# Two batches of queries and sums in one transfer, keys stored part by part, and a mask row packed into the keys where it is alike for all queries

## The chip, the cores and the metric

The kernel runs on one core of a Trainium2 chip, written in Bass: five engines with a program each (TensorE, VectorE, ScalarE, GpSimd, SyncE), which wait for each other by semaphores that the kernel sets and reads itself. The metric is the time of the device for one execution in microseconds (us); before the change its median is 3649.13 us of 3 runs (3645.09 to 3660.26).

## The reference

The model has four layers, each an attention and a feed-forward part, on x of 32 batches x 100 rows x 128 columns; the context has 32 x 1,444 rows. Only the first two attentions are touched, cross attentions of 16 heads of 8 columns with the 1,444 context rows as keys and values:

```python
# layer 0
scores = einsum('bhqd,bhkd->bhqk', q, k) / sqrt(8)
scores = where(mask, scores, -inf)          # mask (1, 1, 100, 1444), true = allowed
out = einsum('bhqk,bhkd->bhqd', softmax(scores), v)
# layer 1: biases on q, k, v; key_padding_mask (32, 1444), true = left out
attn = where(key_padding_mask[:, None, None, :], -inf, attn)
# inputs
_lenS2 = 1444 - randint(..., (32,), 0, 1444 // 4 + 1)
_validS2 = arange(1444)[None, :] < _lenS2[:, None]
mask_1x1xSxS2_bk0 = logical_not(broadcast_to(_validS2[0:1, None, None, :], (1, 1, 100, 1444)))
mask_BxS2_bk0     = logical_not(broadcast_to(_validS2, (32, 1444)))
```

So the first attention's mask is one row, the same for all 100 queries and all batches, and it allows only keys from `_lenS2[0]` on, of which there are at most 361, all among the last 420. The second attention's mask differs from batch to batch and leaves out late keys.

## The kernel before

`build` runs the layers one after the other. Each attention is `layernorm`, then `long_attention`: load the weights, `split_queries`, the keys' part, `normalize_heads`.

**Precision by parts.** Queries and keys are split into three bf16 parts each, and a score is the sum of six products of parts (`TERMS`, `K_PART`, `Q_PART`). For that the six terms are stacked on the partitions: rows 0 to 95 are 6 terms x 16 rows, row 96 (`R_MASK`) is 1.0 in the queries and zero or a mask bias in the keys, rows 97 to 102 carry the negated maximum of the row in three bf16 parts for each of two heads. One matmul of 97 rows gives the scores without the maxima, one of 103 rows the scores minus the maximum.

**Which keys.** The first attention tests on the chip whether the mask allows any of the first 1,024 keys (`count_allowed`: a mask load, a maximum for each query, a matmul that adds them up, a flag that all engines wait for). If not, only tiles 8 to 11 of 128 keys are treated (420 keys, `ncc` = 1, four tiles, the last of 36 keys); the trace shows this branch. The second attention treats all 1,444 (`ncc` = 3, twelve tiles).

**Project stage** (`project_context`). For each batch the context is loaded, keys and values are computed, keys are split into parts on ScalarE, VectorE and GpSimd, and both are stored to DRAM: keys as `k_dram[batch, row, part, key]`, a run of all three parts for a row (L489), values ready to load (L500). The six query terms go to `q_dram`.

**Loop** (`attend_loop`), set-up block first: rows 96 to 102 of every key buffer are loaded (L631), query buffers cleared by GpSimd (L644, L647), mask biases made. Then, for each batch m, SyncE loads keys by six DMAs (`load_keys`, 16 partitions each, eight runs for a partition), queries by two (`load_queries`, runs of 100 bf16), values by one. The first attention has four buffers of each, the second three.
- First product, in 8 x `ncc` pair steps a batch (`use_score1`, L779): two heads of 100 queries x up to 512 keys go to one of two double banks. VectorE takes the maximum of each row (`pair_max`). With a key mask that is one reduction over both heads (L864); with a query mask it is for each head an operation that adds `qm_bias` and takes the maximum, and a read of the result (L868).
- After the last pair of a batch VectorE runs `max_chain` (six small operations, L875 to L885). A matmul turns the maxima (L771, "the turn"), VectorE copies them out (L892), SyncE writes them by two DMAs into rows 97 to 102 of the queries (`max_to_rows`, L722).
- Second product (L791): a tile of 128 keys x 4 heads in each of four banks' turns, three banks in all. With a query mask a third matmul of 400 columns adds `qm_bias` (L795). ScalarE takes the exponential (L840), and TensorE multiplies with the values (L809, 32 instructions for a tile) into one bank for the batch. ScalarE copies that bank out (L846) and SyncE stores it (`store`, L727, runs of 100 float32).

**Order.** TensorE's order is written out: in each tile units 0 and 1 of the second product, one pair step, units 2 and 3, the values of the tile before, the remaining pair steps. `first_of` spreads 8 x `ncc` + 1 pair steps and turns over the tiles of a batch; `LEAD` says how many steps lie between the turn of a batch and its second product (3 in the first attention). SyncE's order in the first attention, for each batch b: store the sums of b - 1, wait until the values of b - 1 are done, load all of batch b + 3, then `max_to_rows(b + 1)`. In the second attention the loads are spread over the tiles: queries, mask and first keys at tile 0, the store at tile 1, values at tile 7, the maxima at tile 10.

## Time and profile before

| what | value |
|---|---|
| median of 3 runs (lowest to highest) | 3649.13 us (3645.09 to 3660.26) |
| profiled execution, its span | 3646.8 us, 3644.9 us |
| mean granted TensorE clock (share of 2.4 GHz) | 0.86 |
| TensorE busy | 2822.6 us, 77% |
| VectorE busy | 2235.1 us, 61% |
| ScalarE busy | 1618.2 us, 44% |
| GpSimd busy | 308.8 us, 8% |
| DMA moved | 347.40 MB in 231,390 packets, 127,835 of them under 512 B |

How to read it: the kernel is a row of stages with different limits, so these shares are averages. A stretch of the span tells more: how long each engine was busy in it, the granted clock and how full the 16 DMA engines were. A line of the order of time has start, length, engine, line of the code, operation, output and inputs, shapes and a count of merged instructions; in brackets stands how long the engine had been idle and what ended that. A matmul's length holds its way through the array, so starts tell the pace better than lengths.

### The profile page before, as it was taken

The numbers are of one execution on the slowest core, as the hardware profiler recorded it, in microseconds if no ns is written. First come the engines' busy times: TensorE is split into PE (matmuls) and PEld (weight loads), VectorE is DVE, ScalarE is ACT, GpSimd is POOL, SyncE is SP. The second block draws the span as 40 slices with busy tenths as digits, with TensorE's granted clock in tenths as the row PEclk, the third lists the DMA queues.
The fourth block names the chain that finished last, engine by engine and source line by source line (L and its number), as shares of the span: only waits on it lengthen the run. The fifth ranks groups of instructions, "written<-read, shape, count | busy, mean of one in ns | idle before, by whom it ended". The sixth has DMA issues, their size and how long they took to land. (4 is left out here: it accounts for less than half of the span.)

```text
span 3644.9 us, 81319 instructions
## 1 busy us (share of the span) xinstructions
PE 2822.6 (77%) x34148; PEld 1802.9 (49%) x34148; DVE 2235.1 (61%) x3906; ACT 1618.2 (44%) x3422; POOL 308.8 (8%) x236
## 2 busy tenths in 40 slices
PE   5589997616883899898989999676268569999867
PEld 3356664304550555555555555443156347765534
DVE  3377774595444777787878777235544239975433
ACT  2255554233540555565656555333224125533434
POOL 1300000001441000000000000000200004420100
PEclk7799998758995899999999999877678659988778
DMA  4845553003998475756667565000263013310000
GB/s 156 257 84 103 98 100 71 10 0 133 414 411 157 67 110 87 109 94 102 97 100 109 94 104 87 32 7 22 84 113 69 32 29 105 101 37 1 1 6 19
DMA packets 231390, 347.40 MB, mean 95 GB/s; under 512 B 127835, under 2 KB 169519, under 8 KB 226283
## 3 DMA queue, kind: packets, MB, share of 16 engines
q1 hardware_dynamic: 228466, 327.93, 40.5%
q10 hardware_dynamic: 2592, 14.75, 1.0%
q8 instruction: 244, 4.00, 0.5%
q14 instruction: 88, 0.72, 0.1%
HBM read 219.53 MB, written 122.16 MB: 94 GB/s over the span
## 5 line engine op out<-in xcount | busy, mean ns | idle before, releaser
L840 ACT ACTIVATE probs<-score 128x400 f32<-128x400 f32 (+1 forms) x2048 | 888.2, 504 | 719.5 <-PE score L791 518.2
L864 DVE TENSOR_REDUCE row_max<-score 100x2 f32<-100x1024 f32 (+1 forms) x768 | 859.4, 1158 | 266.3 <-PE score L779 265.4
L779 PE MATMUL score<-k_pack,q_blk 97*100 97x512 bf16 (+1 forms) x2048 | 616.9, 389 | 143.0 <-DMA q_blk<-q_split 80.2
L791 PE MATMUL score<-q_blk,k_pack 103*128 103x200 bf16 (+1 forms) x4096 | 603.0, 255 | 47.7 <-DMA q_blk<-max_rows 39.1
L791 PEld LDWEIGHTS score<-q_blk,k_pack 103*128 103x128 bf16 (+1 forms) x4096 | 358.0, 99 | 318.0 <-ACT probs L840 60.2
L809 PE MATMUL acc<-probs,v_ext 128*9 128x100 f32 x16384 | 467.1, 253 | 34.9 <-issue 33.7
L809 PEld LDWEIGHTS acc<-probs,v_ext 128*9 128x9 f32 x16384 | 334.2, 91 | 137.3 <-issue 127.7
L868 DVE CUSTOM_DVE_ANT_0 score<-score,qm_bias 100x420 f32<-100x420 f32 x512 | 290.3, 626 | 102.8 <-PE score L779 102.7
L779 PEld LDWEIGHTS score<-k_pack,q_blk 97*100 97x100 bf16 x2048 | 203.2, 129 | 289.6 <-issue 97.7
L1807 PE MATMUL kv<-w2kv,ctx 128*128 128x256 f32 (+1 forms) x768 | 196.6, 396 | 6.8 <-DMA ctx<-in_ctxT 5.4
L515 PE MATMUL kb<-ctx,wk 128*128 128x420 f32 (+1 forms) x256 | 121.3, 598 | 70.4 <-DMA ctx<-in_ctxT 70.2
L795 PE MATMUL score<-ident_b,qm_bias 100*128 100x400 bf16 (+1 forms) x512 | 171.3, 335 | 0.0
L1807 PEld LDWEIGHTS kv<-w2kv,ctx 128*128 128x128 f32 (+1 forms) x768 | 132.0, 185 | 36.7 <-issue 12.3
L1845 POOL TENSOR_TENSOR vals<-raw,total 128x512 f32<-128x512 f32 x96 | 101.6, 1058 | 512.4 <-DVE total L1870 512.4
L585 POOL TENSOR_TENSOR k_part<-k_rest,k_part 128x420 bf16<-128x420 f32 (+1 forms) x64 | 125.4, 1961 | 193.4 <-DVE k_part L559 193.4
L574 DVE SCALAR_TENSOR_TENSOR k_rest<-kb,bk,k_part 128x512 f32<-128x512 f32 (+1 forms) x96 | 63.7, 714 | 118.7 <-ACT k_part L539 118.4
L1456 POOL MEMSET q_blk<- 103x12800 bf16 x1 | 10.8, 10770 | 1479.3 <-POOLq L1379 1479.3
L524 PEld LDWEIGHTS vb<-wv,ctx 128*128 128x128 f32 (+1 forms) x1024 | 121.0, 184 | 29.9 <-issue 21.0
L524 PE MATMUL vb<-wv,ctx 128*128 128x128 f32 (+1 forms) x1024 | 133.8, 278 | 0.0
L205 ACT ACT_TABLE_LOAD x13 | 16.7, 1283 | 223.2 <-PEq L93 119.8
L1560 PE MATMUL score<-causal_b,ident_b 100*100 100x400 bf16 x128 | 48.8, 382 | 80.3 <-DMA q_blk<-q_split 79.4
L1836 ACT ACTIVATE keys<-keys 128x512 f32<-128x512 f32 x96 | 60.5, 630 | 111.2 <-DVE keys L1856 110.8
(304 smaller groups left out, 3672.6 us busy)
## 6 DMA issues: line engine op xcount, KB each, us to landing
k_pack<-k_split SPq DMA_DIRECT2D x192, 361.0 KB
v_ext<-v_ext SPq DMA_DIRECT2D x64, 864.0 KB, 10.1
ctx<-in_ctxT SPq DMA_DIRECT2D x64, 722.0 KB, 6.2
k_split<-k_part SPq DMA_DIRECT2D x32, 1083.0 KB, 13.2
k_pack<-k_split SPq DMA_DIRECT2D x192, 105.0 KB, 4.1
sums<-acc_sb SPq DMA_DIRECT2D x96, 200.0 KB, 3.4
v_ext<-v_ext SPq DMA_DIRECT2D x64, 288.0 KB, 4.2
k_split<-k_part SPq DMA_DIRECT2D x32, 315.0 KB, 4.3
```

The lines of the kernel that those rows point to most:

```text
L515: pe.matmul(kb[j % 4][:, 0:w], wk[:, :], ctx[n % 3][:, k * KC:k * KC + w], start=True, stop=True)\
L524: ins = pe.matmul(vb[j % 4][0:w, t * P:(t + 1) * P], ctx[n % 3][:, s:s + w], wv[:, :], start=True, stop=True)
L585: pool.tensor_tensor(parts[v][:, 2, :], rest[v][:, :], parts[v][:, 1, :], ALU.subtract).then_inc(k3_made, 1)
L779: ins = pe.matmul(banks[0:S, a, 0:w], q_blk[v][0:R_MASK + 1, p, a, :], k_pack[v][0:R_MASK + 1, p, k * KC:k * KC + w], start=True, stop=True)
L791: ins = pe.matmul(bank[0:w, 2 * S * pp:2 * S * (pp + 1)], k_pack[v][:, 2 * x + pp, t * KT:t * KT + w], q_blk[v][:, 2 * x + pp, :, :].rearr ...
L795: ins = pe.matmul(bank[0:w, 0:4 * S], qm_bias[:, t * KT:t * KT + w], ident_b[:, :, :].rearrange("q k c -> q (k c)"), start=False, stop=Tru ...
L809: ins = pe.matmul(acc[32 * g:32 * g + HD + 1, S * x:S * x + S], v_ext[v][0:w, t, 4 * x + g, :], probs[0:w, t % 2, x, g * S:(g + 1) * S], s ...
L840: act.activation(probs[0:w, t % 2, x, :], score2[unit % 3][0:w, 0:4 * S], ACT.Exp).then_inc(exps, 1)
L864: dve.tensor_reduce(row_max[:, :, p, k], banks[0:S, :, 0:w], AX.X, ALU.max).then_inc(score1_used, 1)
L868: ins = dve.tensor_tensor_reduce(s, s, qm_bias[:, k * KC:k * KC + w], 1.0, -3e38, ALU.add, ALU.max, row_max[:, a, p, k:k + 1])
L1807: ins = pe.matmul(kv[g][0:w, t, :, :], ctx[u][:, s:s + w], wkv[:, :], start=True, stop=True)
L1845: pool.tensor_tensor(vals[k][:, :, :, :], raw[k][:, :, :, :], wide(total[k]), ALU.mult).then_inc(vals_made, 1)
```

## The change

Five things, in both long attentions unless said otherwise:
- Keys go to DRAM part by part, `k_dram[batch, part, row, key]`. The store writes three runs for a row; a key load reads one run for a partition (8 x 420 or 8 x 1,444 bf16).
- Queries are kept for two batches in one buffer `q_pair` (three such buffers in the first attention, two in the second), loaded for even batches only, in runs of 200 bf16, with a semaphore of their own. Sums are kept for two batches and stored after odd ones.
- In the first attention the test is now `general_mask`: the flag is 0 if no early key is allowed and every late key is allowed for all queries or for none. Then the late branch gets no query mask: the bias of the mask's one row is made, written to DRAM and broadcast into row 96 of every key buffer in the set-up block. With that `pair_max` is the plain reduction and the mask matmul of the second product is left out.
- In the set-up block the wait for the rows stands ahead of the mask's load.
- In the first attention `LEAD` is 5, and SyncE's order is: store, wait, three key loads, `max_to_rows`, three key loads, queries, values.

The diff, cut to its core:

```diff
-            def attend(first_tile):
-                self.attend_keys(wk_t, wv_t, bk_t, q_parts, q_dram, sums, query_mask, key_mask, first_tile)
+            def attend(first_tile, query_mask, key_mask, allowed):
+                self.attend_keys(wk_t, wv_t, bk_t, q_parts, q_dram, sums, query_mask, key_mask, allowed, first_tile)
...
-                early = self.count_allowed(c, query_mask, LATE * KT)
-                with self.nc.If(early > 0):
-                    attend(0)
+                general = self.general_mask(c, query_mask, LATE * KT)
+                with self.nc.If(general > 0):
+                    attend(0, query_mask, None, 0)
                 with self.nc.Else():
-                    attend(LATE)
+                    attend(LATE, None, query_mask[0:1, :].to_broadcast([B, S2]), 1)
...
+            mask, some, ones = self.sb(c2, "mask", [S, S2], U8), self.sb(c2, "some", [S, 1]), self.sb(c2, "ones", [S, 1])
+            late, left, mixed = self.sb(c2, "late", [S, rest]), self.sb(c2, "left", [1, rest]), self.sb(c2, "mixed", [1, 2])
...
+                sp.dma_start(mask[:, :], query_mask).then_inc(mask_in, 16)
...
+                pe.wait_ge(reduced, 3)
+                pe.matmul(count[0:1, 0:1], some[:, :], ones[:, :], start=True, stop=True)
+                pe.matmul(totals[0:1, 0:rest], ones[:, :], late[:, :], start=True, stop=True).then_inc(counted, 1)
...
-                dve.tensor_reduce(some[:, :], mask[:, :], AX.X, ALU.max).then_inc(reduced, 1)
+                dve.tensor_reduce(some[:, :], mask[:, 0:width], AX.X, ALU.max).then_inc(reduced, 1)
+                dve.tensor_copy(late[:, :], mask[:, width:]).then_inc(reduced, 1)
                 dve.wait_ge(counted, 1)
-                dve.tensor_copy(flag[:, :], count[0:1, 0:1]).then_inc(flag_set, 1)
+                dve.tensor_scalar(left[:, :], totals[0:1, 0:rest], -1.0, float(S), ALU.mult, ALU.add).then_inc(stepped, 1)
+                dve.tensor_copy(mixed[:, 1:2], count[0:1, 0:1]).then_inc(stepped, 1)
+                dve.wait_ge(stepped, 2)
+                dve.tensor_tensor(left[:, :], left[:, :], totals[0:1, 0:rest], ALU.min).then_inc(stepped, 1)
+                dve.wait_ge(stepped, 3)
+                dve.tensor_reduce(mixed[:, 0:1], left[:, :], AX.X, ALU.max).then_inc(stepped, 1)
+                dve.wait_ge(stepped, 4)
+                dve.tensor_tensor(flag[:, :], mixed[:, 0:1], mixed[:, 1:2], ALU.max).then_inc(flag_set, 1)
                 dve.wait_ge(flag_set, 1)
...
-        k_dram = nc.dram_tensor(f"k_split_{self.uid}", [B, P, 3, nkeys], BF16, kind="Internal").ap()
+        k_dram = nc.dram_tensor(f"k_split_{self.uid}", [B, 3, P, nkeys], BF16, kind="Internal").ap()
...
                     sp.wait_ge(k3_made, n + 1)
-                    sp.dma_start(k_dram[n], parts[n % D][:, :, :]).then_inc(k_stored[n % D], 16)
+                    sp.dma_start(k_dram[n].rearrange("s r k -> r s k"), parts[n % D][:, :, :]).then_inc(k_stored[n % D], 16)
...
-        NB = 3 if ncc > 1 else 4
+        NB, NQ = (3, 2) if ncc > 1 else (4, 3)
...
-            q_blk = [sb(f"q_blk{v}", [R_ALL, NP, 2, S], BF16) for v in range(NB)]
+            q_pair = [sb(f"q_pair{v}", [R_ALL, NP, 2, 2, S], BF16) for v in range(NQ)]
...
-            acc_sb = [sb(f"acc_sb{v}", [P, 4 * S]) for v in range(2)]
+            acc_sb = [sb(f"acc_sb{v}", [P, 4, 2, S]) for v in range(2)]
...
+                    sp.wait_ge(filled, 16 * NB)
...
                         sp.wait_ge(mask_out, 16)
-                    sp.wait_ge(filled, 16 * NB)
+                        if allowed:
+                            for t in k_pack:
+                                sp.dma_start(t[R_MASK:R_MASK + 1, :, :],
+                                             km_dram[0:1, :].unsqueeze(1).to_broadcast([1, NP, nkeys])).then_inc(filled, 16)
+                            sp.wait_ge(filled, 32 * NB)
 
                 @block.gpsimd
                 def _(pool):
-                    for t in q_blk:
-                        pool.memset(t[:, :, :, :], 0.0).then_inc(cleared, 1)
-                    pool.wait_ge(cleared, NB)
-                    for t in q_blk:
-                        pool.memset(t[R_MASK:R_MASK + 1, :, :, :], 1.0)
+                    for t in q_pair:
+                        pool.memset(t[:, :, :, :, :], 0.0).then_inc(cleared, 1)
+                    pool.wait_ge(cleared, NQ)
+                    for t in q_pair:
+                        pool.memset(t[R_MASK:R_MASK + 1, :, :, :, :], 1.0)
...
-                        dve.tensor_scalar(km_bias[:, :], km_u8[:, :], NEG, None, ALU.mult).then_inc(mask_made, 1)
+                        if allowed:
+                            dve.tensor_scalar(km_bias[:, :], km_u8[:, :], -1.0, -NEG, ALU.add, ALU.mult).then_inc(mask_made, 1)
+                        else:
+                            dve.tensor_scalar(km_bias[:, :], km_u8[:, :], NEG, None, ALU.mult).then_inc(mask_made, 1)
...
+            queries_in = [self.sem(c, f"queries_in{v}") for v in range(NQ)]
...
-            n_keys = 16 * (TERMS + 2 + (key_mask is not None))
+            n_keys = 16 * (TERMS + (key_mask is not None and not allowed))
+
+            def q_blk(m):
+                return q_pair[(m // 2) % NQ][:, :, :, m % 2, :]
+
             q_rows = q_dram.rearrange("s (d a p) n -> a (s d) p n", d=HD, a=2)
             G = NP * ncc
-            LEAD = 4 if ncc > 1 else 3
+            LEAD = 4 if ncc > 1 else 5
...
-                    sp.dma_start(k_pack[v][16 * s:16 * s + 16, :, :], k_dram[m, :, K_PART[s], :].rearrange("(r p) k -> r p k", p=NP))\
+                    sp.dma_start(k_pack[v][16 * s:16 * s + 16, :, :].rearrange("r p k -> r (p k)"),
+                                 k_dram[m, K_PART[s], :, :].rearrange("(r p) k -> r (p k)", p=NP))\
...
                 def load_queries(m):
-                    v = m % NB
-                    for a in range(2):
-                        sp.dma_start(q_blk[v][a:R_MASK:2, :, a, :], q_rows[a, :, :, m * S:(m + 1) * S]).then_inc(keys_in[v], 16)
+
+                    v = (m // 2) % NQ
+                    for a in range(2 if m % 2 == 0 else 0):
+                        sp.dma_start(q_pair[v][a:R_MASK:2, :, a, :, :].rearrange("r p k q -> r p (k q)"),
+                                     q_rows[a, :, :, m * S:(m + 2) * S]).then_inc(queries_in[v], 16)
...
+                    load_rest(m)
+
+                def load_rest(m):
+                    if key_mask is not None and not allowed:
                         load_mask(m)
                     load_queries(m)
                     load_values(m)
...
                 def store(b):
-                    sp.wait_ge(acc_out, b + 1)
-                    sp.dma_start(sums[:, :, b * S:(b + 1) * S], acc_sb[b % 2][:, :].rearrange("p (s q) -> p s q", s=4))\
-                        .then_inc(acc_stored[b % 2], 16)
+
+                    if b % 2:
+                        v = (b // 2) % 2
+                        sp.wait_ge(acc_out, b + 1)
+                        sp.dma_start(sums[:, :, (b - 1) * S:(b + 1) * S], acc_sb[v][:, :, :, :].rearrange("p s k q -> p s (k q)"))\
+                            .then_inc(acc_stored[v], 16)
...
@@ -737,9 +771,14 @@
                             store(b - 1)
                         if m < B:
                             sp.wait_ge(avs, nt * b)
-                            load(m)
+                            for s in range(3):
+                                load_keys(m, s)
                         if b + 1 < B:
                             max_to_rows(b + 1)
+                        if m < B:
+                            for s in range(3, TERMS):
+                                load_keys(m, s)
+                            load_rest(m)
                         continue
...
                     if i == 0:
                         pe.wait_ge(keys_in[v], n_keys * (m // NB + 1))
+                        pe.wait_ge(queries_in[(m // 2) % NQ], 32 * (m // 2 // NQ + 1))
...
-                        ins = pe.matmul(bank[0:w, 2 * S * pp:2 * S * (pp + 1)], k_pack[v][:, 2 * x + pp, t * KT:t * KT + w],
-                                        q_blk[v][:, 2 * x + pp, :, :].rearrange("r a q -> r (a q)"),
+                        ins = pe.matmul(bank[0:w, 2 * S * pp:2 * S * (pp + 1)].rearrange("k (a q) -> k a q", a=2), k_pack[v][:, 2 * x + pp, t * KT:t * KT + w],
+                                        q_blk(b)[:, 2 * x + pp, :, :],
...
-                    if b >= 2:
-                        act.wait_ge(acc_stored[b % 2], 16 * (b // 2))
-                    act.activation(acc_sb[b % 2][:, :], acc[:, 0:4 * S], ACT.Copy).then_inc(acc_out, 1)
+                    v = (b // 2) % 2
+                    if b >= 4 and b % 2 == 0:
+                        act.wait_ge(acc_stored[v], 16 * (b // 4))
+                    act.activation(acc_sb[v][:, :, b % 2, :], acc[:, 0:4 * S].rearrange("p (s q) -> p s q", s=4), ACT.Copy)\
+                        .then_inc(acc_out, 1)
```

## Rows read from the trace of the kernel before

**Rows 1.** busy time by stretch: length, engine busy us (instructions), PEclk, DMA share, GB/s

```profile
80.00:140.00 60.00, 50.04 (x258) 32.30 (x257) 22.34 (x51) 29.44 (x76) 25.16 (x26) 1.00 1.01 354
189.00:618.00 429.00, 398.50 (x6149) 266.68 (x6149) 319.32 (x1189) 244.55 (x544) 0.00 (x0) 0.99 0.48 90
920.00:1080.00 160.00, 132.99 (x736) 93.04 (x735) 67.03 (x98) 79.58 (x169) 70.10 (x24) 1.00 1.01 415
```

**Rows 2.** VectorE's instruction groups, 168 to 618 us: busy, mean ns, idle before

```profile
L868 DVE CUSTOM_DVE_ANT_0 score<-score,qm_bias 100x420 f32<-100x420 f32 x512 | 290.3, 626 | 102.8 <-PE score L779 102.7
...
L868 DVE DVE_READ_ACCUMULATOR2_ANT row_max<- 100x1 f32 x512 | 72.5, 142 | 0.0
```

**Rows 3.** TensorE's waits, 168 to 618 us: total us, times, longest

```profile
PE score L791 <- DMA q_blk<-max_rows: 29.1, 29, 4.2
```

**Rows 4.** order of time, TensorE, first attention: start, us, instructions, idle before

```profile
404.53 0.35 PE L791 MATMUL score<-q_blk,k_pack 103*128 103x200 bf16 x2 [0.55 <-DMA q_blk<-max_rows]
...
407.56 0.34 PE L791 MATMUL score<-q_blk,k_pack 103*128 103x200 bf16 x2
...
418.07 0.34 PE L791 MATMUL score<-q_blk,k_pack 103*128 103x200 bf16 x2 [1.01 <-DMA q_blk<-max_rows]
```

**Rows 5.** order of time, the mask test of the first attention

```profile
50.04 1.22 DVE L428 TENSOR_REDUCE some<-mask 100x1 f32<-100x1024 uint8 x1 [2.01 <-DMA mask<-in_query_mask]
```

**Rows 6.** order of time, set-up of the first loop, GpSimd

```profile
148.40 5.78 POOL L644 MEMSET q_blk<- 103x1600 bf16 x4 [3.86 <-POOLq L468]
...
154.23 5.66 POOL L647 MEMSET q_blk<- 1x1600 bf16 x4
```

**Rows 7.** order of time, TensorE, second attention

```profile
1715.78 0.51 PE L791 MATMUL score<-q_blk,k_pack 103*128 103x200 bf16 x4
1716.12 0.52 PE L779 MATMUL score<-k_pack,q_blk 97*100 97x420 bf16 x2
...
1717.85 0.56 PE L779 MATMUL score<-k_pack,q_blk 97*100 97x420 bf16 x2
1718.24 0.51 PE L791 MATMUL score<-q_blk,k_pack 103*128 103x200 bf16 x4
```

**Rows 8.** order of time, VectorE, second attention

```profile
1715.98 1.97 DVE L864 TENSOR_REDUCE row_max<-score 100x2 f32<-100x840 f32 x2 [0.49 <-PE score L779]
...
1725.73 1.03 DVE L864 TENSOR_REDUCE row_max<-score 100x2 f32<-100x840 f32 x1 [5.32 <-PE score L779]
...
1727.97 1.22 DVE L864 TENSOR_REDUCE row_max<-score 100x2 f32<-100x1024 f32 x1
```

**Rows 9.** order of time, SyncE's DMA issues, first attention

```profile
407.83 0.59 SPq L727 DMA_DIRECT2D sums<-acc_sb  x1
408.47 4.80 SPq L694 DMA_DIRECT2D k_pack<-k_split  x6
413.31 1.26 SPq L705 DMA_DIRECT2D q_blk<-q_split  x2
...
415.28 1.55 SPq L722 DMA_DIRECT2D q_blk<-max_rows  x2
```

**Rows 10.** DMA issues: count, KB each, median us from issue to landing

```profile
k_pack<-k_split SPq DMA_DIRECT2D x192, 105.0 KB, 4.1
...
q_blk<-q_split SPq DMA_DIRECT2D x128, 75.0 KB, 3.4
```

**Rows 11.** order of time, set-up and start of the second loop

```profile
1111.64 0.98 SPq L631 DMA_DIRECT2D k_pack<-in_rows  x3
...
1123.33 0.90 DVE L659 TENSOR_SCALAR km_bias<-km_u 32x1444 bf16<-32x1444 uint8 x1 [8.66 <-DMA km_u<-in_key_mask]
...
1126.38 3.83 SPq L694 DMA_DIRECT2D k_pack<-k_split  x6
...
1148.65 1.95 PE L779 MATMUL score<-k_pack,q_blk 97*100 97x512 bf16 x4 [53.83 <-DMA q_blk<-q_split]
```

**Rows 12.** TensorE's waits, 1149 to 2330 us

```profile
PE score L779 <- DMA k_pack<-k_split: 31.4, 20, 3.2
```

More of the change, by code:

```diff
@@ L414, in _ @@
             def _(sp):
-                sp.dma_start(mask[:, :], query_mask[:, 0:width]).then_inc(mask_in, 16)
+                sp.dma_start(mask[:, :], query_mask).then_inc(mask_in, 16)
                 sp.wait_ge(flag_set, 1)
@@ L419, in _ @@
             def _(pe):
-                pe.wait_ge(reduced, 2)
-                pe.matmul(count[0:1, 0:1], some[:, :], ones[:, :], start=True, stop=True).then_inc(counted, 1)
+                pe.wait_ge(reduced, 3)
+                pe.matmul(count[0:1, 0:1], some[:, :], ones[:, :], start=True, stop=True)
+                pe.matmul(totals[0:1, 0:rest], ones[:, :], late[:, :], start=True, stop=True).then_inc(counted, 1)
                 pe.wait_ge(flag_set, 1)
@@ L440, in count_allowed, with attend_keys @@
         return nc.values_load(flag[0:1, 0:1], min_val=0, max_val=S)
-    def attend_keys(self, wk, wv, bk, q_parts, q_dram, sums, query_mask, key_mask, first_tile):
+    def attend_keys(self, wk, wv, bk, q_parts, q_dram, sums, query_mask, key_mask, allowed, first_tile):
         nc = self.nc
@@ L713, in load @@
                         load_keys(m, s)
-                    if key_mask is not None:
+                    load_rest(m)
+                def load_rest(m):
+                    if key_mask is not None and not allowed:
                         load_mask(m)
```

21 lines of the change are left out of this document (11 added, 10 removed).

## The prediction

> **What bounds the kernel now.** I read four views: the busy time by stretch, the instruction groups of the first attention's loop, its waits, and then the order of time of single batches on TensorE, VectorE and SyncE.
>
> By stretch [rows 1], the project stages of both long attentions (80 to 140 us and 920 to 1080 us lie inside them) keep the 16 DMA engines full (share 1.01) at 354 and 415 GB/s: there a transfer is the bound, and engine work is free. The first attention's loop (189 to 618 us, 429 us, 13.4 us for each of 32 batches) has TensorE busy for 398.5 of 429 us at a granted clock of 0.99, VectorE for 319, ScalarE for 245, DMA 0.48. So TensorE sets the pace, and VectorE's 512 masked maxima of 626 ns, each followed by a 142 ns read of its result [rows 2], are second. The loop's one large TensorE wait is for the transposed maxima that come back by DMA: 29.1 us in 29 waits [rows 3]. One batch [rows 4]: a tile of 128 keys takes 3.03 us (404.53 to 407.56), a batch 13.54 (404.53 to 418.07) with a wait of 1.01 in it. Without the wait that is 12.53, which is four tiles of 3.03 and 0.41 more for the turn of the maxima and the short last tile.
>
> **The change part by part.** Times are against the profiled execution, 3646.8 us (span 3644.9).
>
> *The test of the mask* is in nobody's shadow: every engine waits for the flag. It gains a copy of 420 mask columns, a two-pass product over 420 columns and four more small operations, one after the other. The nearest row is the 1024-column reduction of the mask, 1.22 us [rows 5]. If a 420-column step on VectorE costs 0.4 to 0.6 (by columns) and the product 1 to 2, I get +4; ends +1.5 and +7.
>
> *The key store* goes to memory in three pieces a row: 384 runs per batch in place of 128 (840 bytes in place of 2,520; in the second attention 2,888 in place of 8,664). Per batch an engine now moves 24 runs, 52,032 bytes or 170,816. At the two rates of [rows 1] these take 2.35 and 6.59 us; the line through both is 0.0356 ns a byte plus 20.7 ns a run. Sixteen runs more are 0.33 us, times 32 batches 10.6 us, in each attention: +21. Since this estimate is a line through two points, the ends are 0 and twice it, +42.
> The Trainium skill, in "DMA: Bandwidth & Descriptors" (Specifications), puts line rate at runs of 512 bytes and more, so by it the 840-byte runs cost nothing and the sum would be 21 us lower. The rates differ here with runs of 1,680 to 2,520 bytes against 5,776 to 8,664, so I keep the row's line.
>
> *Set-up of the first loop.* GpSimd's eight memsets of 1,600 elements (5.78 and 5.66 us, [rows 6]) set its length. Three pair buffers need six memsets of 3,200; if the time follows the elements (1.44 us each, so 2.88), that is 17.3 in place of 11.4, +5.8 (by a fixed cost each it would be -2.8). The new chain on SyncE (mask bias out to memory, then broadcast into four key buffers, each of its steps waiting some 2 us for a DMA, as [rows 5] shows for a mask: about 14 us) hides behind the memsets; if they were short, it would cost +3. Four batches are loaded ahead of the first maxima, and four query DMAs fewer at 0.63 us of issue each (two in 1.26, [rows 9]) give back 2.5. Together +3; ends -3 and +8.
>
> *The first loop.* TensorE loses the mask product (one of 400 columns for each bank), VectorE gets one plain maximum over both halves. The second attention already runs this very tile: with two 420-key pairs in it the next tile starts 2.46 us later (1715.78 to 1718.24, [rows 7]), against 3.03. A batch of TensorE work is then 4 x 2.46 + 0.41 = 10.25. ScalarE (245 us, 7.6 a batch) has room. VectorE: two such reductions take 1.97 and the pair spacing is 0.94; from the last reduction of a batch to the next one 2.24 us pass, as the chain of six small operations stands between [rows 8]. So a batch is 8 x 0.94 + 1.30 + 0.25 for the copy of the turned maxima = 9.1 us. That fits into 10.25, but not evenly. By the new order (lead 5) the chain falls in tile 0, the turn at the end of tile 1 and three pairs in tile 3. With zero at tile 0: pairs start at 0.34, 2.07 and 2.80, the turn at 4.53, the next pair at 4.96. VectorE starts at 0.9, needs 2.24 + 0.94 + 0.94 + 0.25 and is through at 5.3; the pair at 4.96 wants a score bank that is free at 5.1. The three pairs of tile 3 come within 2.2 us against 2.8 of VectorE, which makes the next batch's first pair wait 0.5, and that shift makes the later wait 0.3. I take 10.25 + 0.75 = 11.0 us a batch: 352 in place of 429, **-77**.
>
> The wait for the maxima: with lead 5 the turned rows are copied at 6.0; SyncE issues their two DMAs then, after three key loads (issue from 2.8 to 5.2; in every second batch the store and the sums' copy come first, as at 407.83 in [rows 9], until about 6). From that issue to the waiting product 2.8 us passed before (415.28 in [rows 9] to 418.07 in [rows 4]): 8.9, before 11.0. So the 29 us go; they are part of the 77.
>
> What is late next: behind the maxima on SyncE stand three key loads (until 9.6), in every second batch two query loads (10.8), then values. A key lands 4.1 us and a query 3.4 after issue [rows 10], so the last key is in at 13.0 and the queries at 13.6. The first product of that batch wants them in the following batch's tile 0, at 11.0 + 2.6 = 13.6. Before, lead and order left 5 us there; now it is a draw. I take no wait; a late landing costs up to 1.5 us in a batch. Ends for the loop: -101 (10.25 a batch) and -39 (12.2).
>
> *Set-up of the second loop.* The load of the key mask now waits for the three loads of rows, instead of queueing behind them. Rows issued at 1111.64 and the mask landed at 1123.33 [rows 11]; one DMA's latency of some 2 us is added: +2.3, ends 0 and +5. One query load fewer ahead: -1.
>
> *The second loop* keeps its arithmetic. Only its loads change: keys in one run of 23,104 bytes for a partition in place of eight of 2,888, queries and sums every second batch. Its one wait for loads is 31.4 us in 20 [rows 12]. In the batches without a query load and a sums store, keys start about 2 us earlier, which is more than the 1.6 of a wait; in the others nothing changes. So half goes: -15, ends 0 and -31.
>
> Sum: 4 + 21 + 3 - 77 + 2 - 1 - 15 = -63, or 3584 for the profiled execution. The median of the runs shown, 3649.13, is 2.3 above that execution: 3586 to 3587.
>
> **The rivals.**
> *A: the first loop is TensorE's alone,* 10.25 a batch, and the second loop loses half its wait. For: nothing on VectorE adds up to more than 9.1. Against: the pairs come in bunches. 24 us less, and with cheaper stores (say half) 35 less: about 3552.
> *B: a new wait for keys and queries takes the place of the one for maxima.* For: the draw at 13.6. Against: DMA share is only 0.48 and falls. At 12.2 a batch, 38 more: 3625.
> *C: the stores cost twice the line,* as runs off any round address may: 3608.
> *D, slower than before: the whole-row key loads of the second loop land later.* That loop waits for keys already, so every 0.1 us on one of the six loads of a batch is 0.6 x 32 = 19 us. A load that takes 0.35 us longer eats the whole gain of 63; 0.6 longer gives about 3587 + 115 = 3702. Against: six key loads and the first batch's mask and queries took from 1126.38 to 1148.65, 22.3 us, or some 3.4 each after 2 of latency; and the three loads of rows, whose runs are 23,104 bytes for a partition already, took 11.7 us in all [rows 11], about 3.2 each. Long runs are not seen to be slower.
> The Trainium skill, in "SBUF — State Buffer" (Door 1: The DMA port swizzle), lets a transfer into 16 partitions reach 4 ports of 27.2 GB/s, whatever its runs: 3.4 us for a key load of 361 KB before and after, by which D falls and no gain comes from the long runs either. The trace agrees (3.4).
> *E: the change does not do what it says:* the flag sends the first attention down the general path with all 1,444 keys. The reference's mask is one row broadcast to all queries and false for the first 1,083 keys, so both terms of the flag are 0. It would add more than 600 us.
>
> **How the numbers follow.** Forecast 0.50 (3587, own range 3565 to 3605), A 0.15, B 0.20, C 0.08, D 0.06, E 0.01. Half a percent, 18 us, is about what can be told from no change, so the same is 3631 to 3667. The forecast, A, C and two thirds of B are faster (0.86), the rest of B is the same (0.08), D and E slower (0.06). Range 3540 to 3632: it holds all but the lower part of A, the upper third of B, and D and E.
>
> **What would show it.** In the changed profile the first loop should last about 352 us with tiles of 2.46; no wait for the maxima there; waits of TensorE on the row maxima of some 0.5 at a batch's first pair. A wait for keys or queries in that loop speaks for B, none of either kind for A. The project stretches should keep DMA share 1 with lower GB/s (about 310 and 395); unchanged rates put the stores at nothing. Memsets of about 2.9 us show the set-up right. In the second loop the waits for keys should come in every second batch; if they come in all and are longer, it is D, and the forecast is wrong.

## Result, and the profile after

The changed kernel takes 3547.09 us (median of four runs, 3546.91 to 3553.5) against 3647.11 for the kernel before in the same session: a ratio of 0.9736, 95% interval 0.9686 to 0.9786. I had forecast 3587, with an own range of 3565 to 3605: the sign and the main mechanism came out, the gain was 100 us where I had worked out 60. The time lies below that own range, and inside the wider one of 3540 to 3632, which reaches down into rival A. The profiled execution took 3553.5 us (span 3551.7), against 3646.8 and 3644.9 before.

Each stage below begins with an instruction that both profiles have: the first load of the context (SyncE), the first clearing of a query buffer (GpSimd), the first second product (TensorE), the first load of the sums for the division (SyncE). Lengths are differences of these starts, in us; the last column is the term of my sum.

| stage | before | after | difference | predicted |
|---|---|---|---|---|
| start and mask test | 57.8 | 61.7 | +3.9 | +4 |
| first projection (key stores) | 90.7 | 96.8 | +6.1 | +10.6 |
| set-up and prologue of the first loop | 40.8 | 42.4 | +1.6 | +3 |
| first loop | 429.1 | 357.8 | -71.3 | -77 |
| between the attentions | 262.2 | 263.5 | +1.3 | 0 |
| second projection (key stores) | 231.2 | 234.2 | +3.0 | +10.6 |
| set-up and prologue of the second loop | 83.9 | 85.3 | +1.4 | +1.3 |
| second loop | 1135.7 | 1103.4 | -32.3 | -15 |
| rest | 1313.6 | 1306.7 | -6.9 | 0 |
| span | 3644.9 | 3551.7 | -93.2 | -63 |

Busy time by stretch of the changed kernel (columns as in [rows 1], the stretches moved with the stages):

```profile
85.00:145.00 60.00, 47.09 (x239) 30.39 (x240) 20.76 (x48) 26.83 (x71) 23.25 (x24) 1.00 1.05 328
201.00:558.00 357.00, 329.93 (x5633) 214.99 (x5631) 273.68 (x459) 240.87 (x544) 0.00 (x0) 0.98 0.44 107
860.00:1020.00 160.00, 133.62 (x719) 92.23 (x717) 66.80 (x96) 80.17 (x168) 68.55 (x24) 0.98 1.02 407
1142.00:2245.00 1103.00, 1018.90 (x16866) 655.75 (x16864) 860.84 (x955) 675.82 (x1568) 0.00 (x0) 0.97 0.59 94
```

The projections still keep the DMA engines full, at 328 and 407 GB/s in place of 354 and 415: the shorter runs cost something, but less than I took (310 and 395). The first loop does 5,633 matmuls in place of 6,149: the product with the mask is gone, so the short path with the packed row was taken.

One batch of the first loop on TensorE (start, us, instructions, idle before). The batch that I had walked through on paper is here:

```profile
390.49 0.51 PE L831 MATMUL score<-q_pair,k_pack 103*128 103x200 bf16 x4
391.42 0.56 PE L819 MATMUL score<-k_pack,q_pair 97*100 97x420 bf16 x2 [0.43 <-DVE row_max L906]
...
396.43 0.56 PE L819 MATMUL score<-k_pack,q_pair 97*100 97x420 bf16 x2 [0.23 <-DVE row_max L906]
...
401.50 0.51 PE L831 MATMUL score<-q_pair,k_pack 103*128 103x200 bf16 x4
402.43 0.56 PE L819 MATMUL score<-k_pack,q_pair 97*100 97x420 bf16 x2 [0.43 <-DVE row_max L906]
```

From 390.49 to 401.50 are 11.01 us, against 13.54 in [rows 4]; I had 11.0, with stalls of 0.5 at the first pair step in tile 0 and 0.3 after the turn, and these are 0.43 and 0.23. Without them the batch is 10.35, where I had 10.25: that the sum came out to 0.01 is in part luck. The whole loop's waits (total us, times, longest) have neither the maxima of [rows 3] nor keys:

```profile
PE score L819 <- DVE row_max L906: 19.1, 57, 0.4
...
PE score L819 <- DMA q_pair<-q_split: 1.0, 2, 0.6
```

The set-up of the first loop, on GpSimd and SyncE: the clearing takes 8.40 and 8.29 in place of 5.78 and 5.66 [rows 6], so 16.7 where I had 17.3, and the mask's chain on SyncE (load, store, four broadcasts) is done before it ends.

```profile
158.43 8.40 POOL L661 MEMSET q_pair<- 103x3200 bf16 x3 [4.69 <-POOLq L480]
166.89 8.29 POOL L664 MEMSET q_pair<- 1x3200 bf16 x3
```

```profile
163.65 0.32 SPq L648 DMA_DIRECT2D km_u<-in_query_mask  x1
...
168.54 2.70 SPq L654 DMA_DIRECT2D k_pack<-key_mask_bias  x4
```

The second loop's waits on TensorE (same columns) have no line for keys at all, where [rows 12] had 31.4 us:

```profile
PE score L819 <- DVE row_max L906: 27.8, 40, 1.6
PE acc L849 <- issue: 22.2, 15, 4.1
PE score L819 <- issue: 13.1, 9, 3.6
```

That reads as if the key waits had gone. The traces below show that it is mostly a new label on the same wait, and that the loop got shorter in other places.

### The profile page after: what moved, and what is told of

Its sections match the earlier page's. It is cut to its first block and busy times, and to the rows that moved or that the text cites. A ratio compares the mean times of both kernels' runs of the same rounds, so it can differ in the third digit from the quotient of the medians.

```text
span 3551.7 us, 79418 instructions
## 1 busy us (share of the span) xinstructions
PE 2746.7 (77%) x33638; PEld 1748.5 (49%) x33638; DVE 2195.7 (62%) x3143; ACT 1615.1 (45%) x3422; POOL 317.1 (9%) x232
## 5 line engine op out<-in xcount | busy, mean ns | idle before, releaser
L906 DVE TENSOR_REDUCE row_max<-score 100x2 f32<-100x840 f32 (+1 forms) x1024 | 1110.5, 1125 | 308.0 <-PE score L819 306.4
L819 PE MATMUL score<-k_pack,q_pair 97*100 97x512 bf16 (+1 forms) x2048 | 617.4, 390 | 156.4 <-DMA q_pair<-q_split 89.8
L831 PE MATMUL score<-q_pair,k_pack 103*128 103x200 bf16 (+1 forms) x4096 | 564.4, 254 | 20.6 <-DMA q_pair<-max_rows 9.6
L831 PEld LDWEIGHTS score<-q_pair,k_pack 103*128 103x128 bf16 (+1 forms) x4096 | 348.7, 99 | 271.2 <-ACT probs L880 65.0
L819 PEld LDWEIGHTS score<-k_pack,q_pair 97*100 97x100 bf16 x2048 | 197.2, 128 | 311.7 <-issue 181.4
L1849 PEld LDWEIGHTS kv<-w2kv,ctx 128*128 128x128 f32 (+1 forms) x768 | 132.6, 185 | 37.5 <-issue 12.7
L205 ACT ACT_TABLE_LOAD x13 | 16.7, 1283 | 223.0 <-PEq L93 118.8
L527 PEld LDWEIGHTS kb<-ctx,wk 128*128 128x128 f32 x256 | 45.8, 199 | 128.0 <-DMA ctx<-in_ctxT 92.8
L551 ACT ACTIVATE k_part<-kb,bk 128x512 bf16<-128x512 f32 (+1 forms) x96 | 58.1, 660 | 106.9 <-DMA k_split<-k_part 86.9
```

The costliest lines, as they stand in the source:

```text
L527: pe.matmul(kb[j % 4][:, 0:w], wk[:, :], ctx[n % 3][:, k * KC:k * KC + w], start=True, stop=True)\
L819: ins = pe.matmul(banks[0:S, a, 0:w], q_blk(m)[0:R_MASK + 1, p, a, :], k_pack[v][0:R_MASK + 1, p, k * KC:k * KC + w], start=True, stop=True)
L831: ins = pe.matmul(bank[0:w, 2 * S * pp:2 * S * (pp + 1)].rearrange("k (a q) -> k a q", a=2), k_pack[v][:, 2 * x + pp, t * KT:t * KT + w], ...
L906: dve.tensor_reduce(row_max[:, :, p, k], banks[0:S, :, 0:w], AX.X, ALU.max).then_inc(score1_used, 1)
L1849: ins = pe.matmul(kv[g][0:w, t, :, :], ctx[u][:, s:s + w], wkv[:, :], start=True, stop=True)
```

## The experiments

Times are medians with the ratio to the kernel before and its 95% interval; loop lengths come from each one's profiled execution. The edits are cut to their core.

**The change in parts.** Four kernels: the change with the old key layout, the kernel before with the new key layout alone, the kernel before with two-batch queries and sums alone (lead and SyncE's order as before), and the change with the mask as a product in the loop.

The change with the old key layout:

```
- k_dram [B, 3, P, nkeys]; sp.dma_start(k_dram[n].rearrange("s r k -> r s k"), ...)
+ k_dram [B, P, 3, nkeys]; sp.dma_start(k_dram[n], ...)
- sp.dma_start(k_pack[v][16*s:16*s+16].rearrange("r p k -> r (p k)"), k_dram[m, K_PART[s]]...)
+ sp.dma_start(k_pack[v][16*s:16*s+16], k_dram[m, :, K_PART[s], :]...)
```

> The changed kernel with the keys stored and loaded as before (runs of all three parts of a row in memory, eight runs for a partition in a load). Theory 1, the load of whole rows is what removed the second loop's waits for keys: they return with 25 to 31 us, the second loop goes from 1104 to about 1130 us, the two project stages get about 6 and 3 us shorter, in all about 3547 + 26 - 9 = 3564 us. Theory 2, the fewer and longer transfers of queries and sums removed them: they stay near 0, only the project stages get shorter, about 3538 us.

Measured: 3571.54, ratio 0.9794 [0.9757, 0.9832].

The kernel before with the same lines the other way round:

> The kernel before with only the keys stored and loaded part by part. Theory 1 (whole-row loads): the second loop's waits for keys, 31 us before, are gone, the loop goes from 1136 to about 1108 us, the project stages get 6 and 3 us longer, in all some 19 us under the kernel before, about 3628. Theory 2 (queries and sums): the waits stay at about 31 us and the kernel gets 9 us slower, about 3656.

Measured: 3623.15, ratio 0.9933 [0.9906, 0.9961].

The kernel before with query buffers for two batches (q_pair, one load and one semaphore for two batches) and a store of the sums after every second batch:

```
+ q_pair = [sb(f"q_pair{v}", [R_ALL, NP, 2, 2, S], BF16) for v in range(NQ)]
+ for a in range(2 if m % 2 == 0 else 0): sp.dma_start(q_pair[v][a:R_MASK:2, :, a, :, :]..., q_rows[a, :, :, m*S:(m+2)*S])
+ if b % 2: sp.dma_start(sums[:, :, (b-1)*S:(b+1)*S], acc_sb[v]...)
```

> The kernel before with only the two-batch queries and sums. Theory 1: the second loop's waits for keys stay, at 15 to 31 us, as they stay in each batch that loads queries; about 3635 to 3650 us. Theory 2: they go to near 0 and the loop to about 1105 us, about 3620 us. In the first loop the order of the loads is as before, so its waits for the maxima should stay near 29 us, or fall by the third of a microsecond a batch that fewer issues save.

Measured: 3613.56, ratio 0.9901 [0.9867, 0.9934].

The change with the mask of the first attention as before (the general path's arithmetic on the 420 late keys):

```
- attend(LATE, None, query_mask[0:1, :].to_broadcast([B, S2]), 1)
+ attend(LATE, query_mask, None, 0)
```

> The changed kernel with the query mask kept as it was in the first attention's loop (mask product on TensorE, masked maximum on VectorE), all else changed. If the mask is the larger part of the first loop's gain and the order and the lead only took the wait for the maxima away, a batch is 12.5 us against 11.0: loop about 400 us against 357, in all about 3547 + 43 = 3590. If the lead and the order made the gain, it stays near 357 and 3547; if the mask made all of it, the loop goes back to 429 and the time to about 3618.

Measured: 3604.95, ratio 0.9878 [0.9843, 0.9912].

What follows for the first loop: 429.1 us before; 413.9 with the keys alone and 413.1 with the pairs alone; 420.7 with everything but the packed mask; 357.8 with everything. Each of the two memory edits by itself takes the wait for the maxima nearly away (3.9 and 5.3 us in place of 29.1), and having both gives nothing on top. So the mask, put on last, is worth 63 of the 71 us (420.7 to 357.8), and the shorter queue with lead and order the other 8. The 63 are TensorE's own work: it is busy for 407.3 us with mask products (the row below, columns as in [rows 1]) and 329.9 without, while its idle time grows from 13 to 27. The edit takes the product from TensorE and the adding of the bias from VectorE together; no run parts the two.

```profile
200.00:620.00 420.00, 407.27 (x6146) 267.02 (x6144) 317.72 (x1187) 245.26 (x544) 0.00 (x0) 0.99 0.38 91
```

In the kernel with mask products the batch is 13.04 us, where I had taken 12.53 for a batch without a wait for the maxima (TensorE, order of time: the same pair of two batches, 13.04 apart):

```profile
383.80 0.56 PE L819 MATMUL score<-k_pack,q_pair 97*100 97x420 bf16 x2 [0.26 <-DVE row_max L910]
...
396.84 0.56 PE L819 MATMUL score<-k_pack,q_pair 97*100 97x420 bf16 x2 [0.26 <-DVE row_max L910]
```

The old layout in the changed kernel costs 8.5 in the first loop (366.3 against 357.8); its waits for queries there are 6.1 us in 7 (1.0 in 2 in the whole change).

The stores: over the nine profiles with the new layout, those further down among them, the first projection takes 94.4 to 98.2, over the four with the old one (before twice, old keys, pairs alone) 88.8 to 92.7; the second 233.5 to 237.5 against 231.2 to 232.4. Means: +5.4 and +3.5, so 8.9 us in place of my 21.

**Lead and order.** Lead 3 in place of 5 in the changed kernel, then SyncE's old order (all loads of a batch, then the maxima) with lead 5:

```
- LEAD = 4 if ncc > 1 else 5
+ LEAD = 4 if ncc > 1 else 3
```

> The changed kernel with the first attention's lead back at 3 uses of a score bank in place of 5. The turn of the maxima then falls two uses later, some 2.4 us of an 11.0 us batch. Theory 1 (the lead is what hides the way of the maxima through memory): the turned rows are copied at 8.4 in place of 6.0, and 2.8 us later they are wanted at 11.0, so the wait for the maxima is back with 0.3 to 1.5 us in each of 31 batches, first loop 367 to 404 us, total 3557 to 3592. Theory 2 (it is the shorter queue of SyncE alone, as in the two kernels that have half of the change each and lead 3, where that wait was 2.5 and 2.9 us in all): no such wait, first loop 350 to 360, total about 3545.

Measured: 3547.93, ratio 0.9718 [0.9676, 0.9759]; first loop 352.6 us, a batch 10.82. TensorE's waits in that loop:

```profile
PE score L831 <- DMA q_pair<-max_rows: 8.5, 31, 1.2
PE score L819 <- DVE row_max L906: 6.1, 24, 0.3
```

A wait for the maxima is back in every batch, as theory 1 says, but at 0.27 us, and the waits on the row maxima are 13 us shorter (6.1 against 19.1): the larger lead hides the one and makes the other. Total and loop are theory 2's. Lead 5 is worth nothing here.

```
- for s in range(3): load_keys(m, s)   # then max_to_rows(b + 1), then load_keys 3 to 5 and the rest
+ load(m)                              # then max_to_rows(b + 1)
```

> The changed kernel with SyncE's old order in the first attention: all loads of a batch, then the maxima, in place of three key loads, the maxima, and the rest. Theory 1 (the order matters): in batches with queries the loads are issued until about 7.5 us into the batch, the maxima follow and are wanted at 11.0; where they come 0.5 us late in half of the batches the loop is 8 to 16 us longer, total 3555 to 3563. Theory 2 (with lead 5 the rows have room behind all loads: issue at 7.5 and 2.8 us more make 10.3, before 11.0): no wait for maxima, total 3547 within 6.

Measured: 3572.44, ratio 0.9773 [0.9729, 0.9818]; first loop 373.9 us, a batch 11.7 on average.

```profile
PE score L826 <- DMA q_pair<-max_rows: 16.0, 21, 1.2
PE score L814 <- DVE row_max L901: 6.9, 22, 0.4
```

```profile
205.00:579.00 374.00, 343.70 (x5633) 220.46 (x5633) 275.82 (x459) 238.38 (x544) 0.00 (x0) 0.94 0.53 102
```

The order matters: the total is 25 us longer, and in the profiles 16 of that lie in the first loop. The wait for the maxima is back, but the waits on the row maxima are shorter (6.9 against 19.1), so that TensorE's idle time grows by 3 us only. The rest is busy time (343.7 against 329.9) at a granted clock of 0.94 in place of 0.98. Seven of the eight falls to half clock (1.2 GHz) within this loop, its end apart, begin 2.0 to 2.5 us after a wait for the maxima of 0.8 us or more; the whole change has two falls there. So most of the price is the clock's, behind waits that by themselves are small. My arithmetic for theory 2 (issue at 7.5, in time at 10.3) was too short.

**Is it bunching?** The nine uses of the score banks in a batch as 2, 3, 2, 2 over the tiles in place of 2, 2, 2, 3:

```
+ done = (G + 1) * t // nt if ncc > 1 else (0, 2, 5, 7, 9)[t]
```

> The changed kernel with the nine uses of the score banks in a batch of the first attention spread as 2, 3, 2, 2 over its four tiles (the three hold the turn of the maxima, which is short on VectorE) in place of 2, 2, 2, 3. Theory 1 (the 0.75 us above TensorE's own 10.25 in a batch are stalls because pairs come in bunches): the batch falls to 10.25 to 10.7, the loop by 10 to 24 us, total 3523 to 3537. Theory 2 (they are not from the spacing, but a fixed cost of the turn and the short tile): the batch stays at 11.0, total 3547 within 6.

Measured: 3550.04, ratio 0.9707 [0.9662, 0.9752]; first loop 353.2, a batch 10.90. Neither theory's number: two stalls became one of nearly the same size. TensorE, then VectorE, in order of time:

```profile
394.50 0.23 PE L811 MATMUL score<-ident_b,max_parts 100*48 100x100 bf16 x1
395.33 0.56 PE L820 MATMUL score<-k_pack,q_pair 97*100 97x420 bf16 x2 [0.60 <-DVE row_max L907]
```

```profile
393.21 0.17 DVE L928 TENSOR_TENSOR max_parts<-max_rest,max_parts 100x16 bf16<-100x16 f32 x1
393.31 1.97 DVE L907 TENSOR_REDUCE row_max<-score 100x2 f32<-100x840 f32 x2
```

After the chain of six small operations (through at 393.38) two reductions are still to be done, until 395.28; the pair behind the turn wants the bank that the second of them reads. Spreading the uses moves the backlog that the chain makes, it does not remove it. Without the stall the batch is 10.90 - 0.60 = 10.30: the 10.25 that I had for TensorE alone.

**How much does the second loop vary?** The kernel before, unchanged, a second time:

> The kernel before, unchanged, profiled a second time: how far does its second loop vary from execution to execution? It lasted 1135.7 us, with 31.4 us of key waits, and 1081 to 1118 in the kernels with parts of the change. Theory 1 (the change takes some 30 us from that loop by its loads): again 1130 to 1140 with key waits of about 31. Theory 2 (the gain there was larger than the key waits because the first profile was a long one): 1105 to 1125.

Measured: 3642.04; second loop 1126.2 us. Its waits there:

```profile
PE score L779 <- DMA k_pack<-k_split: 36.7, 26, 2.6
PE acc L809 <- issue: 33.1, 25, 2.5
```

It lies between the two bands, nearer to theory 1. Six other kernels have the changed kernel's second loop (mask rows, lead 3, old order, even, and two below, one of them with stores added late in each batch): 1081.2, 1094.4, 1100.2, 1100.6, 1091.7, 1086.3, with 1103.4 a mean of 1094.0, against 1131.0 for the two profiles before. So the gain is about 37, with some 10 us of scatter in one profile; a single pair of profiles can't split it finer.

Here is TensorE's idle time in that loop, summed over all its rows. The waits ahead of a batch's first pair, the first pair step that uses its keys (where [rows 12] stood), stand apart whatever their label, and so do the "issue" waits elsewhere, for which the profile shows no releaser:

| second loop | length | first pairs | "issue" elsewhere | TensorE busy |
|---|---|---|---|---|
| before, two profiles | 1135.7, 1126.2 | 33.8, 37.1 | 41.1, 37.5 | 1028.0, 1022.5 |
| keys alone | 1110.2 | 32.9 | 30.2 | 1016.1 |
| pairs alone | 1117.5 | 21.3 | 35.6 | 1025.5 |
| change, old keys | 1109.0 | 26.6 | 31.6 | 1016.7 |
| whole change, seven profiles: mean | 1094.0 | 29.2 | 20.8 | 1011.5 |
| their lowest and highest | 1081.2, 1103.4 | 24.8, 34.8 | 18.3, 26.6 | 999.3, 1018.9 |

The gain of 37 is some 6 at the first pairs, 18 of "issue" and 14 of busy time (the granted clock was 0.96 and 0.97 before, 0.97 to 0.99 after).

What the "issue" waits wait for, the DMA records of the traces show. The queues carry the engines' instructions too; in the changed kernel (queue, kind: packets, MB, share of the 16 engines' time):

```profile
q8 instruction: 240, 3.93, 0.5%
```

These packets are of 16 KB each, 132 of them in the second loop. The thirteen profiles have 166 "issue" waits of 0.9 us and more away from first pairs, and every one ends 1.2 to 2.1 us after such a packet was through; by chance about one in eight would. Every one also began 10 to 19 us after a batch's first key load, while its keys were on their way: there an instruction packet takes 1.6 to 1.8 us (medians), at other times 1.0 to 1.2. As far as a trace can tell, TensorE waits here for its next instructions, which come over the same DMA engines as the keys.

The busy time goes with the waits. Of the 152 falls to half clock in the second loops (the last 20 us of each left out), 151 begin during a wait of TensorE of 0.8 us or more or at most 3 us behind it, in stretches that fill some 16% of the loop. Before, TensorE was at half clock for 85 and 68 us, with the whole change for 51 on average. Half of that difference is 13 us, my estimate of what the higher clock gives back; the busy time fell by 14.

Why the key waits seem to be gone: one batch of the changed kernel, on TensorE, VectorE and SyncE.

```profile
1745.65 0.52 PE L819 MATMUL score<-k_pack,q_pair 97*100 97x420 bf16 x2
...
1747.38 0.56 PE L819 MATMUL score<-k_pack,q_pair 97*100 97x420 bf16 x2
...
1749.58 0.60 PE L819 MATMUL score<-k_pack,q_pair 97*100 97x512 bf16 x2 [1.30 <-DVE row_max L906]
```

```profile
1745.51 1.97 DVE L906 TENSOR_REDUCE row_max<-score 100x2 f32<-100x840 f32 x2 [0.49 <-PE score L819]
1747.97 1.03 DVE L906 TENSOR_REDUCE row_max<-score 100x2 f32<-100x840 f32 x1 [0.49 <-PE score L819]
```

```profile
1728.16 12.25 SPq L719 DMA_DIRECT2D k_pack<-k_split  x6
```

The pair at 1749.58 uses the bank of two pairs back (1745.65), which VectorE had read by 1747.48; TensorE was ready at 1748.28. VectorE is named because its event at 1749.0 is the last one seen, but it was for the other bank. The pair was waiting for its keys: their semaphore got its last increment at 1749.49, 0.09 us ahead of it. So it is in 23 of the 29 batches whose keys are loaded within the loop, whatever the label (24 and 27 in the two profiles before, there 0.14 us ahead). The keys were asked for from 1728.16, 21.4 us earlier; before, a batch with a labelled wait had 21.7 from the first key load to that pair, 1630.91 to 1652.61:

```profile
1630.91 1.22 SPq L694 DMA_DIRECT2D k_pack<-k_split  x2
```

```profile
1652.61 0.60 PE L779 MATMUL score<-k_pack,q_blk 97*100 97x512 bf16 x2 [1.76 <-DMA k_pack<-k_split]
```

The label moved with the queries, not with the layout: they have a semaphore of their own since they are loaded for two batches, and the pair waits for both. With the keys alone, queries and keys on one semaphore, the line is still there; with the pairs alone and with the old keys in the changed kernel it is gone. So the first three expectations above, which went by that line, tested the label and not the loads.

```profile
PE score L780 <- DMA k_pack<-k_split: 32.1, 25, 2.5
```

**Do the "issue" waits hang on the number of packets?** The second loop moves 71,626 DMA packets before and 31,690 after. Three extra stores in each of its batches, 400 runs of 200 bytes each, bring that to 67,363; first among the key loads, then late in the batch.

```
+ if 2 <= t <= 4:     # second kernel: 8 <= t <= 10
+     sp.dma_start(extra[b, t - 2].rearrange("s q k -> q s k"), ident_b[:, :, :]).then_inc(extra_out, 16)
```

> The changed kernel with three extra stores in each batch of the second loop, of 400 runs of 200 bytes each, issued right behind the third to fifth key load; nothing reads them. It restores the number of DMA packets of a batch in that loop (about 1,100 in the changed kernel, 2,400 before). Theory 1 (the changed kernel's shorter instruction-fetch stalls there, 19 to 27 us against 37 to 41 before, come from fewer packets in the queues): these stalls return to 33 to 41 us. Theory 2 (they do not hang on packets): they stay at 19 to 27. In both the first pair of a batch may wait longer, by up to 1.5 us a batch, since the extra runs stand among the keys; the loop is 1110 to 1150 us, total 3555 to 3595.

> The same three extra stores in the ninth to eleventh tile of a batch, after the keys have landed, where the DMA engines are idle. Theory 1 in its narrow form (a fetch is late only where it stands behind key loads, 13 to 21 us after a batch's loads begin, as all stalls of the profiles do): the stalls stay at 19 to 27 us, loop 1095 to 1105, total 3547 within 6. If the number of packets counts wherever they are, 33 to 41 us and a total of 3560 to 3570. Theory 2: 19 to 27.

Measured: 3567.09, ratio 0.9805 [0.9753, 0.9858], second loop 1116.9; and 3552.2, ratio 0.973 [0.9696, 0.9765], second loop 1086.3. TensorE's waits of the first:

```profile
PE score L828 <- issue: 32.6, 14, 4.7
PE acc L858 <- issue: 13.3, 14, 1.6
```

and of the second:

```profile
PE score L828 <- issue: 14.7, 12, 3.2
PE acc L858 <- issue: 14.1, 13, 2.7
```

Theory 1 falls: with the packets put back the "issue" waits apart from the first pairs are 18.0 us, at the lower end (20.2 with the late stores). What grew is the wait ahead of the first pairs, to 52.4 from 29.2, 0.8 us in each of 29 batches, and it grew under the label "issue" (32.6 on the score line against 13.1). There the label hides a wait for keys: they land 0.7 us later. Runs elsewhere in the batch cost nothing that shows.

What makes the waits for instructions fewer stays open. They are 31.6 to 41.1 us in the four profiles with the old key layout and 18.0 to 30.2 in the nine with the new one, but the nearest two, 31.6 and 30.2, each have one of the two memory edits without the other. Nor are the instruction packets quicker: while keys are on their way the median packet takes 1.6 us before and 1.7 to 1.8 in the changed kernel.

**A version that may be better.** Even spacing, and in the set-up the key mask loaded ahead of the rows, and the rows of ones written by VectorE as each buffer is cleared:

```
+ sp.dma_start(km_u8[:, :], key_mask[:, key0:])      # now ahead of the loads of "rows"
- pool.wait_ge(cleared, NQ); pool.memset(t[R_MASK:R_MASK + 1], 1.0)
+ dve.wait_ge(cleared, v + 1); dve.memset(t[R_MASK:R_MASK + 1], 1.0)
```

> The kernel with uses of the score banks spread 2, 3, 2, 2, and with two edits in the set-up of the loops: the key mask is loaded ahead of the rows in place of behind them, and VectorE writes the rows of ones (each as soon as its buffer is cleared) in place of GpSimd after all three. Theory 1 (the memsets bound the first set-up and the mask behind the rows the second): the first falls from 42.5 to about 36, the second from 85 to about 80, total about 3538. Theory 2 (something else that starts as late, such as SyncE's own chain for the mask, ends the set-up): both set-ups stay within 2 us, total about 3548.

Measured: 3540.97, ratio 0.9692 [0.9664, 0.972]. The second set-up falls from 85.3 to 81.5, theory 1's part; the first does not (44.6 against 42.4). VectorE takes the same 2.73 us for a row of ones as GpSimd, and starts late, behind its own work for the mask:

```profile
164.03 3.01 DVE L675 TENSOR_SCALAR km_bias<-km_u 32x420 bf16<-32x420 uint8 x1
167.75 2.73 DVE L680 MEMSET q_pair<- 1x3200 bf16 x1 [0.72 <-issue]
...
174.44 2.73 DVE L680 MEMSET q_pair<- 1x3200 bf16 x1 [0.62 <-issue]
```

Its interval overlaps that of the change, so it is not shown to be faster.

## Why the prediction was right, and where it was not

*The first loop, -77, measured -71.* The step held down to the batch: 11.01 us against 11.0, stalls of 0.43 and 0.23 against 0.5 and 0.3, no wait for the maxima, none worth naming for keys or queries. The loop is 6 us longer than 352: 27 batches take 11.00 or 11.01, and the 6 us lie mostly in the first (11.69), in one with a fall to half clock (12.70) and in the last two (11.57 and 13.5). What I put down to lead and order was misjudged in its parts: lead 3 does as well, and the order is worth 16 in the loop, most of them by the clock, which I had not in the sum.

*The key stores, 10.6 in each attention, measured 5.4 and 3.5.* This is the first mis-sized term. A line through two rates of unlike stretches [rows 1] charged every run 20.7 ns. The rule of the Trainium skill that I set against it ("DMA: Bandwidth & Descriptors", Specifications: line rate from 512 bytes) has 0; the measured 8.9 of 21 lies nearly halfway, so here the measurement goes against both.

*The second loop, -15, measured -32 in this pair of profiles and some -37 over all.* This is the step that failed, and not by its size alone. I let half of the key waits of [rows 12] go, in the batches without a query load. In fact they fell by some 6 of 35 us, and not in those batches: in the changed profile the mean wait ahead of a first pair is 0.83 with a query load and 0.88 without. My own sign, waits in every second batch, did not come. The keys' loads set the time, and they take as long as before: from a batch's first key load to the last landing 21.6 us before (median of two profiles), and over the seven of the whole change 21.5 with a query load and 21.2 without. The 30 us that I did not have are fewer waits for instructions and less time at half clock, neither of which I had in the sum. Why the former are fewer is not settled.

The rule that I cited from "SBUF — State Buffer" (Door 1: The DMA port swizzle) of the Trainium skill, by which the bandwidth of a load follows from the ports that its partitions reach, agrees here: these times hardly change from eight runs a partition to one.

*Mask test, set-ups.* +4, +3 and +1.3 came out at +3.9, +1.6 and +1.4. The rest of the program, which is not altered, was 6.9 us shorter, which is within what the other profiles show for it (1302 to 1314).

*The rivals.* A had the nearest time, 3552, but its reason fails: TensorE is not alone, a batch is 11.0, not 10.25 (its second half, cheaper stores, is right). B: the draw at 13.6 was one, 1.0 us of waits for queries in the loop. C: the stores cost less, not more than the line. D: the key loads land no later (21.5 and 21.2 against 21.6); my comparison with the loads of rows said little, as those fill 7 partitions and not 16. E: the matmul count shows the short path.

## What to carry to other kernels

A batch walked through on paper, engine by engine, from single rows gave the loop to 6 of 71 us; the terms read off averages (a rate, a total of waits) missed by half or more. Before a wait is counted as won, place it: work out when its data can be there, and check that time again in the changed profile, against the semaphore's last increment, because a wait can change its label and stay. And profile the old kernel twice where a long stage is to explain a few tens of us.

## What the runs showed that I had not expected

- A label can mislead twice over: ahead of a batch's first pair the releaser was named as keys before, and as VectorE or "issue" after, with 0.8 to 0.9 us of wait in a batch still there.
- In a long unrolled loop TensorE waited 14 to 39 us for instructions (waits of 0.9 us and more), always while a batch's keys were on the DMA engines, and falls to half clock stood behind its waits.
- The second loop of the whole change took 1081 to 1103 us over seven profiles, with TensorE busy for 999 to 1019 us at a granted clock of 0.97 to 0.99.
- In the first attention's loop a key load in one run a partition is issued in 0.42 us (median of the whole change, of the keys alone and of the old order; below, SyncE, two batches with three loads in a row), in place of 0.60 with eight runs (before, old keys, pairs alone). That it lands in 3.2 us in place of 4.1 [rows 10] is mostly the order: with the keys alone it is 3.8, and with the old order 4.0. In the second attention, where a load is 361 KB, keys are in hardly earlier.

```profile
393.19 1.23 SPq L719 DMA_DIRECT2D k_pack<-k_split  x3
...
398.08 2.17 SPq L719 DMA_DIRECT2D k_pack<-k_split  x3
```

- 1,200 extra runs a batch cost some 20 us in all where they stood among the key loads, and nothing that shows 10 us later in the same batch.
